# Product matmuls streamed from the last column to the first, with small gaps between their tiles

**Profiler page.** How to read it: one execution, slowest core, us unless ns; L and a number is a source line. 1 busy time by engine, 2 the same in 40 slices (tenths; PEclk the granted TensorE clock), 3 DMA queues, 4 the chain that set the end, 5 groups by cost and what they waited for, 6 DMA issues and landing times.

```text
span 2122.3 us, 29216 instructions
## 1 busy us (share of the span) xinstructions
PE 2116.4 (100%) x9323; PEld 1750.0 (82%) x9323; DVE 1624.2 (77%) x3692; ACT 783.0 (37%) x1408; POOL 621.6 (29%) x400
## 2 busy tenths in 40 slices
PE   9999999999999999999999999999999999999999
PEld 7888888888888888888888888888888888888887
DVE  5777787876878867888777877778877787777855
ACT  5252332524334243342433424234242332523321
POOL 2330424304243141421404224042240423304222
PEclk9999999999999999999999999999999999999999
DMA  5323323233323324133332333323333323233211
GB/s 164 80 80 80 93 77 70 79 94 85 87 52 86 93 81 98 40 99 79 98 80 51 108 59 99 80 59 99 77 82 80 79 80 79 79 80 96 63 40 60
DMA packets 211420, 172.07 MB, mean 81 GB/s; under 512 B 7417, under 2 KB 200193, under 8 KB 203265
## 3 DMA queue, kind: packets, MB, share of 16 engines
q1 hardware_dynamic: 211168, 171.08, 31.7%
q10 hardware_dynamic: 160, 0.14, 0.0%
HBM read 137.63 MB, written 33.55 MB: 81 GB/s over the span
## 4 chain that ended last, share of the span: by engine, by line
PE 100%; DVE 0%; ACT 0%; issue 0%; DVEq 0%; POOL 0%; POOLq 0%
PE work L922 22%; PE work L924 22%; PE work L923 22%; PE o_ps L922 11%; PE o_ps L924 11%; PE o_ps L923 11%; PE o_ps L1055 1%; PE work L965 0%; PE work L1069 0%; DVE res L798 0%; PE work L1062 0%; PE o_ps L1034 0%; DVE v_lo L745 0%; ACT v_hi L454 0%; DVEq L72 0%
## 5 line engine op out<-in xcount | busy, mean ns | idle before, releaser
L834 DVE TENSOR_TENSOR prob<-e_sb,prob 128x512 f32<-128x512 f32 x256 | 223.5, 873 | 270.4 <-ACT e_sb L517 268.5
L922 PE MATMUL work<-hT_hi,uT_hi 128*128 128x512 f32 x1024 | 398.3, 389 | 0.0
L923 PE MATMUL work<-hT_lo,uT_hi 128*128 128x512 f32 x1024 | 398.3, 389 | 0.0
L924 PE MATMUL work<-hT_hi,uT_lo 128*128 128x512 f32 x1024 | 398.3, 389 | 0.0
L922 PE MATMUL o_ps<-v_hi,pT_hi 128*128 128x512 f32 x1024 | 398.3, 389 | 0.0
L923 PE MATMUL o_ps<-v_lo,pT_hi 128*128 128x512 f32 x1024 | 398.3, 389 | 0.0
L924 PE MATMUL o_ps<-v_hi,pT_lo 128*128 128x512 f32 x1024 | 398.3, 389 | 0.0
L374 POOL TENSOR_TENSOR prob_sum<-prob 128x512 f32<-128x512 f32 x32 | 41.6, 1300 | 1042.7 <-DVE prob L834 1042.7
L374 POOL TENSOR_TENSOR prob_sum<-prob_sum,prob 128x512 f32<-128x512 f32 x192 | 263.0, 1370 | 225.2 <-DVE prob L834 225.2
L517 ACT ACTIVATE e_sb<-work,s_col 128x512 f32<-128x512 f32 x256 | 175.7, 686 | 392.6 <-PE work L924 392.1
L767 DVE STREAM_TRANSPOSE prob<-adj_in 128x512 f32<-128x512 f32 x256 | 280.7, 1096 | 0.0
(11 more groups left out here) (102 smaller groups left out, 3017.5 us busy)
## 6 DMA issues: line engine op xcount, KB each, us to landing
adj_in<-in_adj_dram SPq DMA_DIRECT2D x256, 256.0 KB, 4.6
xn<-in_x_dram SPq DMA_DIRECT2D x128, 256.0 KB, 5.5
res<-in_x_dram SPq DMA_DIRECT2D x32, 1024.0 KB, 4.8
out_dram<-res SPq DMA_DIRECT2D x31, 1024.0 KB, 3.9
adj_in<-in_L_gnn_Wk_w_dram SPq DMA_DIRECT2D x4, 256.0 KB, 4.4
adj_in<-in_L_gnn_Wq_w_dram SPq DMA_DIRECT2D x4, 256.0 KB, 4.7
res<-in_L_gnn_Wv_w_dram SPq DMA_DIRECT2D x2, 512.0 KB, 7.4
out_dram<-res SPq DMA_DIRECT2D x3, 256.0 KB, 2.7
```

Of the source, the lines that this page charges most:

```text
L834: dve.tensor_tensor(prob[:, u % RING], e_sb[:, u % 2], prob[:, u % RING], ALU.mult).then_inc(prob_ready, 1)
L922: pe.matmul(out_ps, lhs_hi, rhs_hi, start=first, stop=False)
L923: pe.matmul(out_ps, lhs_hi, rhs_lo, start=False, stop=False)
L924: return pe.matmul(out_ps, lhs_lo, rhs_hi, start=False, stop=last)
```

**Timings so far.**

- median of 3 runs: 2124.71 us (2124.22 to 2125.16)
- profiled execution: 2124.05 us, span 2122.3 us
- PE (matmul) busy: 2116.4 us, 9323 instructions
- PEld (weight load) busy: 1750.0 us, 9323 instructions
- DVE, ACT, POOL busy: 1624.2, 783.0, 621.6 us
- granted TensorE clock: 1.0

**Computes.**

```python
h = relu(layernorm(x))                       # x: (16, 1024, 512)
query = h @ Wq.T + bq; key = h @ Wk.T + bk; value = h @ Wv.T + bv
weight = adj * exp(query @ key.T)            # adj: (16, 1024, 1024)
weight = weight / weight.sum(axis=2, keepdims=True)
out = x + weight @ value
```

**Change tried.**

`product` passes its output and both moving operands with their columns in reverse order, so that a matmul reads and writes column 511 first and column 0 last. The results lie where they lay. The stationary operands are unchanged. Four unused tiles of 64, 32, 64 and 64 bytes a partition are allocated ahead of `hT`, `uT`, `v` and `pT`, which shifts the start of those and of all later tiles.

```diff
         wvT_lo = sb("wvT_lo", [P, CH, D], F32R)
 
+        sb("gap_ahead_of_hT", [P, 16])
         hT_hi = sb("hT_hi", [P, CH, N], F32R)
         hT_lo = sb("hT_lo", [P, CH, N], F32R)
+        sb("gap_ahead_of_uT", [P, 8])
         uT_hi = sb("uT_hi", [P, CH, N], F32R)
         uT_lo = sb("uT_lo", [P, CH, N], F32R)
+        sb("gap_ahead_of_v", [P, 16])
         v_hi = sb("v_hi", [P, TILES, D], F32R)
         v_lo = sb("v_lo", [P, TILES, D], F32R)
+        sb("gap_ahead_of_pT", [P, 16])
         pT_hi = sb("pT_hi", [P, RING, BANK], F32R)
         pT_lo = sb("pT_lo", [P, RING, BANK], F32R)
...
             def product(out_ps, lhs_hi, lhs_lo, rhs_hi, rhs_lo, first, last):
 
+                out_ps, rhs_hi, rhs_lo = out_ps[:, ::-1], rhs_hi[:, ::-1], rhs_lo[:, ::-1]
                 pe.matmul(out_ps, lhs_hi, rhs_hi, start=first, stop=False)
                 pe.matmul(out_ps, lhs_hi, rhs_lo, start=False, stop=False)
                 return pe.matmul(out_ps, lhs_lo, rhs_hi, start=False, stop=last)
```

**Effect.** New time over old: 1.0287, so slower.

The changed kernel takes 2185.88 us (median of 4 runs, 2185.10 to 2185.98) against 2124.83 us before (4 runs, 2124.22 to 2125.16): 61 us more, a ratio of 1.0287 with a 95% interval of 1.0269 to 1.0305. The forecast was 2070 us.

What follows compares the result with a forecast made beforehand. The prediction took TensorE's matmul pace to bound the kernel: of 123 us excess over 9216 product matmuls, 9216 x 6 ns = 55 us would go from 2124.7 us, giving 2070 us, range 2005 to 2128 us.

Steps and rivals of the forecast that it cites:

- What bounds the kernel: Whole kernel: TensorE makes up 100% of the chain of waits, so only the pace of 9216 product matmuls counts.
- the 13.3 ns: Product matmuls: 226.7 ns each against 213.3 ns for 512 columns at 2.4 GHz; 123 us of excess in all.
- at the same phase: Moving and stationary tiles: all are multiples of 2 KB long, so both streams begin alike and might meet in memory.
- a gain of 55 us: Product matmuls: a little under half the excess goes, 9216 x 6 ns = 55 us, giving 2070 us.
- The rival it named: Product matmuls: columns read or written backwards lose some rate; 6 ns more each gives 2180 us; slower 0.21.
- The chance of 0.21 for slower: Whole kernel: chance given to a slower time, beside faster 0.52 and same 0.27.
- nothing is added: Whole kernel: instruction counts, bytes and waits stay the same after the change.
- its slow end (2128 us): Whole kernel: upper end of the range 2005 to 2128 us; an unmoved time would be 2124.7 us.

**Why the prediction was wrong.**

The main cause of the loss is that the matmuls read the columns of their moving operand from SBUF backwards, with a step of minus one. Each then takes 233.3 ns instead of 226.7 ns to the start of the next, and 9216 of them make 61 us. With the moving operands alone turned round the kernel took 2185.61 us; with the outputs alone turned round, 2124.71 us.

| what was changed in the kernel before | us |
|---|---|
| nothing (beside the last five rows: 2123.99) | 2124.83 |
| gaps only | 2175.07 |
| backward outputs and operands, and gaps (the change) | 2185.88 |
| backward outputs and operands, no gaps | 2185.95 |
| backward moving operands only | 2185.61 |
| backward outputs only | 2124.71 |
| eight blocks in descending order, columns forward | 2125.29 |
| two halves in ascending order, columns backward | 2185.34 |
| one matmul of three backward | 2145.00 |
| half the stationary columns in one matmul of three, columns forward | 2152.98 |
| the same, outputs and operands backward | 2185.77 |

- **What bounds the kernel.** The prediction said that TensorE sets the time nearly alone and that the whole question is the distance between matmul starts, with 9216 product matmuls to multiply by. That held: the chain of waits stayed with TensorE (99%), and 9216 x 6.67 ns gives 61.4 us where 61.05 us were measured.
- **The step that failed.** It read the 13.3 ns by which a matmul's 226.7 ns exceed 512 cycles of 2.4 GHz as time lost where the moving stream and the weight load, with their tiles at the same phase, meet. Opposite directions and shifted tiles were to make them meet seldom, for a gain of 55 us. No row showed such a meeting, nor in which direction the weights are read. Neither half of the change gained: gaps alone cost 50 us, backward columns alone 61 us. With half the stationary columns loaded beside a third of the matmuls, the load was 134 to 135 instead of 188 ns, and no time came back: 2152.98 us forward, 2185.77 us backward. That the tiles' places bear on the pace was right, but with the sign turned round: of the two layouts tried, the one at the same phase was the faster. What the 13.3 ns consist of no run shows.
- **The rival it named.** It gave as the strongest way to the other side that columns read or written backwards lose some rate, 6 ns a matmul and 2180 us. A loss of that kind is what came, 6.67 ns a matmul and for the reads alone. No row stood behind its 6 ns, so the nearness of 2180 us to the 2185.88 us measured is luck. The chance of 0.21 for slower was too low, since the excess that was to be won had no row behind its cause, while the new read pattern was in every matmul of the chain.
- **Nothing else moves.** The prediction's sentence that nothing is added holds for instructions, but the range took an unchanged time as its slow end (2128 us). With TensorE at 100% there is no slack in which a slower matmul could hide.

The cost goes with reading backwards from column to column, not with crossing the tile from its end: in descending blocks of 64 columns, forward inside, the kernel took 2125.29 us. It is paid by each backward matmul for itself: with one of three backward the kernel took 2145.00 us, 21 us more where a third of 61 us is 20 us. It doesn't grow with the number of backward runs in a matmul: 2185.34 us with two halves. Whether it is paid once a matmul or by the column was not measured; both fit. Nor was the step separated from the starting column: every backward read began in the last column of a run (511 or 255), and the descending blocks began at a multiple of 64. A forward read from such a column was not tried.

The Trainium skill, in Advanced Engine Details and Errata, SBUF Cachelines, says that accesses that follow each other into the same 16-byte line run at full performance. Neighbouring 4-byte columns share lines in either direction, yet backward cost 6.67 ns a matmul here. A cost paid by the column would contradict that sentence and a cost paid once a matmul would not, so these runs do not decide it. Its section PSUM Cachelines says that any non-contiguous pattern slows matmuls significantly; a PSUM output that is contiguous but backward cost nothing (2124.71 us).

Why the gaps cost 50 us forward and nothing on top of backward columns is open. In the values product the moving tile and the output had not moved at all, only the stationary tile by 64 bytes, and the pace went from 226.7 to 233.3 ns. In the `uT` product only the moving tile had moved, by 64 bytes, and the pace went to 228.7 ns. A stretch with no other engine and no DMA at work also had 233.3 ns. So the places of both operands count in a forward matmul's pace; by what mechanism no run shows. The two losses do not add up (gaps and backward columns together took 2185.88 us), which would fit a common cause, but none is shown. The Trainium skill, in TensorE: Matmul & The Clock Gate, Step-by-step: what each phase is for, says that loading the next tile's weights doesn't take SBUF bandwidth from the running matmul. The backward runs agree, 233.3 ns with 128 loaded columns and with 64. Forward, the pace did change with the place of the stationary tile (233.3 ns with the gaps) and with a load of 64 columns in one matmul of three (229.5 ns); whether by bandwidth no run shows. No run turned the stationary operand round.

**What to carry to other kernels.**

Where TensorE is the whole chain, its pace, read from the starts of a dozen matmuls, times their number is the time; a change to the read pattern of the moving operand should be tried on one of the three matmuls first, where a third of the cost shows. Keep the columns of a 4-byte moving operand ascending; if an order must be reversed, reverse whole blocks of it or turn the PSUM output round, which cost nothing here. Before an unused tile is put between operand tiles, time it: here the tiles at multiples of 2 KB from one another were faster than the shifted ones by 50 us. An excess over the ideal pace is no gain in hand until a row says what causes it.

**What was not expected of the hardware.**

- Unused tiles of 64, 32, 64 and 64 bytes between the operand tiles changed the pace of TensorE: the forward kernel went from 2124.83 to 2175.07 us, though no operand's shape, order or count changed.
- A shorter weight load made the forward kernel slower: with a third of the loads at 64 columns (134 ns instead of 188 ns) it took 2152.98 us against 2123.99 us, 3.1 ns more on the average matmul. No run shows why.
- The backward pace was the same 233.3 ns with gaps and without them, beside a full and beside a half weight load.
